# Three DRAM-to-DRAM copies are issued by SyncE instead of ScalarE in a graph kernel

**Profile.** The page is one execution under the profiler, slowest core; times in us unless marked ns, Lnnn a source line. Parts: engine busy times, 40 slices in busy tenths (PEclk is TensorE's granted clock), DMA queues, the critical chain, the costliest instruction groups (busy, mean ns, idle before and its releaser), DMA issues.

```text
span 12925.6 us, 332948 instructions
## 1 busy us (share of the span) xinstructions
PE 9330.7 (72%) x100358; PEld 7590.6 (59%) x100358; DVE 7898.6 (61%) x33887; ACT 3646.1 (28%) x10782; POOL 9136.9 (71%) x9275
## 2 busy tenths in 40 slices
PE   0788888786666666666665677767777678888887
PEld 0566666555555555555554566656667556666665
DVE  4677777658777777777776322222222377777776
ACT  0343444314444444444443000000000022222222
POOL 1677777527777777777776677767777467777776
PEclk9899999858888888888887888888888789999999
DMA  6211111235454545445455889889888511111112
GB/s 168 55 35 35 35 35 35 49 119 159 146 153 143 154 148 148 150 146 154 144 152 165 303 305 308 306 272 318 309 307 303 183 36 31 31 31 31 31 31 46
DMA packets 1141678, 1845.96 MB, mean 143 GB/s; under 512 B 514329, under 2 KB 726422, under 8 KB 1104454
## 3 DMA queue, kind: packets, MB, share of 16 engines
q1 hardware_dynamic: 427962, 1350.65, 28.9%
q0 software_dynamic: 297312, 309.50, 12.6%
q10 hardware_dynamic: 415136, 170.98, 5.3%
HBM read 1324.27 MB, written 542.05 MB: 144 GB/s over the span
## 4 chain that ended last, share of the span: by engine, by line
POOL 54%; issue 20%; PE 10%; DMA 7%; ACTq 3%; DVE 3%; ACT 2%; POOLq 1%; SPq 1%; DVEq 0%
POOL rows L551 54%; DMA rows<-table,idx_now 4%; PE bank L850 3%; PE bank L817 2%; DMA agg<-summed 2%; PE bank L790 1%; PE bank L827 1%; ACT rows L643 1%; PE bank L821 1%; ACTq L653 1%; DMA wide<-agg 1%; ACTq L650 1%; ACT wide L663 1%; ACTq L692 0%; PE bank L780 0%
## 5 line engine op out<-in xcount | busy, mean ns | idle before, releaser
L551 POOL DMA_INDIRECT rows<-table,idx_now x9175 | 9053.1, 987 | 3462.1 <-issue 3367.7
L850 PE MATMUL bank<-hot 128*128 128x196 f32 (+1 forms) x16448 | 3775.0, 358 | 1513.3 <-ACT wide L663 1295.5
L850 PEld LDWEIGHTS bank<-hot 128*128 128x128 f32 (+1 forms) x16448 | 2610.0, 190 | 1982.8 <-DVE hot L1134 1146.6
L827 PE MATMUL bank<-wide,hs 128*64 128x64 f32 (+1 forms) x60368 | 3495.2, 263 | 311.2 <-issue 120.9
L827 PEld LDWEIGHTS bank<-wide,hs 128*64 128x64 f32 x60368 | 2972.8, 148 | 802.0 <-issue 586.8
L663 ACT COPY wide<-bank 128x392 f32<-128x392 f32 x4928 | 2297.9, 484 | 2867.1 <-PE bank L850 2638.3
L1112 DVE COPY idx_now<-idx_all 128x5 int32 (+1 forms) x1835 | 344.8, 188 | 4021.3 <-DMA rows<-table,idx_now 4017.2
L1134 DVE TENSOR_SCALAR hot<-iota_row,rec 128x196 f32<-128x196 f32 x6592 | 2616.0, 397 | 0.0
L817 PE MATMUL bank<-rows,pick 128*64 128x64 f32 (+1 forms) x18350 | 1599.9, 241 | 1163.8 <-DMA rows<-table,idx_now 1159.2
L817 PEld LDWEIGHTS bank<-rows,pick 128*64 128x64 f32 x18350 | 1365.4, 152 | 1574.3 <-issue 1274.0
L1133 DVE TENSOR_SCALAR hot<-iota_row,rec 128x128 f32<-128x128 f32 x6592 | 1880.7, 285 | 44.8 <-issue 21.3
(11 more groups left out here) (144 smaller groups left out, 1667.4 us busy)
## 6 DMA issues: line engine op xcount, KB each, us to landing
wide<-a_dram SPq DMA_DIRECT2D x896, 896.0 KB
a_dram<-wide SPq DMA_DIRECT2D x128, 1792.0 KB
a_dram<-wide SPq DMA_DIRECT2D x128, 1344.0 KB
rows<-table,idx_now POOLq DMA_INDIRECT x9175
attr<-in_edge_attr ACTq DMA_DIRECT2D x126, 800.0 KB
table<-wide SPq DMA_DIRECT2D x49, 512.0 KB, 3.2
agg<-summed ACTq DMA_DIRECT2D x1210, 16.0 KB
table<-hs SPq DMA_DIRECT2D x4, 3136.0 KB, 8.8
```

Of the source, the lines that this page charges most:

```text
L551: pool.indirect_dma_start(out=rows[:, slot, k, 0:D], out_offset=None, in_=table[h], in_offset=bass.IndirectOffsetOnAxis(ap=idx_now[:, slot ...
L827: return nc.tensor.matmul(d_acc[b][half, 0:cols], hs[:, c, :], block_c, start=(c < 2), stop=(c >= NC - 2))
L850: last = nc.tensor.matmul(build[j % 2][:, t * KEYS:(t + 1) * KEYS], hot_of[:, j % RING, t, 0:P], hot_of[:, j % RING, t, P:P + KEYS], start ...
```

**Timings so far.**

- time, median of 3 runs: 12907.07 us (12902.04 to 12911.27)
- profiled execution: 12927.25 us, span 12925.6 us
- PE, PEld busy: 72%, 59%
- DVE (VectorE) busy: 61%
- ACT (ScalarE) busy: 28%
- POOL (GpSimd) busy: 71%
- mean DMA rate: 143 GB/s
- end of the setup, first gather of hop 0: 368.5 us

**Reference program.**

```python
edge_index = jnp.stack([src, dst])
h = jnp.maximum(_layernorm(x), 0.0)
x = x + _L0_gnn_ref(h, edge_index)             # plain sum over the edges
h = jnp.maximum(_layernorm(x), 0.0)
x = x + _L1_gnn_ref(h, src, dst, edge_type_8, edge_weight1, weight, h_bias, loop_weight)
h = jnp.maximum(_layernorm(x), 0.0)
x = x + _L2_gnn_ref(h, edge_index, edge_weight, W, b)    # two hops, normalized by degree
h = jnp.maximum(_layernorm(x), 0.0)
x = x + _L3_gnn_ref(h, ps_w, edge_attr_64, cj, ci, src, dst)  # edges gated by a sigmoid
```

**Patch.** SyncE issues the three copies, that of the weights first (as soon as the five small stores of padding have landed), then, when the stores of `key_nat` and `row_nat` have landed, those of the keys and the rows. ScalarE no longer issues or waits for any of this.

```diff
             sp.dma_start(row_nat.rearrange("(p j) -> p j", p=NATP), nat_hi).then_inc(nat_stored, 16)
             sp.dma_start(key_nat.rearrange("(p j) -> p j", p=NATP), nat[0]).then_inc(nat_stored, 16)
             sp.wait_ge(pads_stored, 16 * HOPS)
+            sp.dma_start(by_start[:, 2, :], overlapping(w_nat)).then_inc(starts_copied, 16)
+            sp.wait_ge(nat_stored, 32)
+            for field, of in enumerate((key_nat, row_nat)):
+                sp.dma_start(by_start[:, field, :], overlapping(of)).then_inc(starts_copied, 16)
             fast = None
             stores = 0
             for h in range(HOPS):
...
             act.dma_start(attr[:, :, :], attr_d[0, :, :, :]).then_inc(attr_in, 16)
-            act.wait_ge(nat_stored, 32)
-            for field, of in enumerate((key_nat, row_nat, w_nat)):
-                act.dma_start(by_start[:, field, :], overlapping(of)).then_inc(starts_copied, 16)
             layernorm()
```

**Predicted.** The prediction took one setup chain, VectorE waiting for ScalarE's squares behind the copies' hand-overs, to set the time: 12907 - 30.7 + about 1 (early weights copy) = 12877 us, range 12862 to 12893 us.

**Effect.** The kernel needs nearly the same time, 0.21% less.

| | before | after |
|---|---|---|
| median | 12907.92 us (12902.04 to 12919.72, 14 runs) | 12882.77 us (12865.45 to 12891.48, 14 runs) |
| ratio | | 0.9979, 95% interval 0.9971 to 0.9987 |
| profiled execution | 12927.25 us | 12872.72 us |

The kernel became 25.2 us faster (12907.92 - 12882.77). The interval of the ratio runs from 0.13% to 0.29%, which is 17 to 37 us.

The account below looks back on a forecast made before the run.

Parts of the forecast that it names:

- the squares begin at about 143.7 us: Setup, first layer norm: ScalarE, freed of the copies, begins the squares at about 143.7 instead of 174.4 us, 30.7 us less.
- the early copy of the weights costs the stores of keys and rows: Setup: the weights copy goes out before the stores of keys and rows have landed, taking back 0 to 3 us.
- The feared case: Setup: weights copy transfers ahead of the two stores, which land 34.7 us later; 12911 us; slower had a chance of 0.03.
- everything down to the first gather of hop 0 moves along: Setup after the squares: all that follows, down to the first aggregation, hangs on the chain and moves with the 30.7 us.
- the copies are done long before they are read: Gathers of records: they begin at about 262 us and find the copies done, with 45 us to spare.
- SyncE may be held to about 173 us: SyncE, table store: asked for at about 164 us, may be held to about 173 us; not needed for over 130 us.
- the table store may queue behind the copies: SyncE's queue: the table store queues behind the copies; nobody needs it until the records are there, over 130 us later.
- 12877 us, 30 us less: Whole kernel: 12907 us less 30.7 us for the squares plus about 1 us for the early weights copy.
- faster by over 0.2% with a chance of 0.61, within 0.2% with 0.36: Whole kernel: chances of 0.61 for faster by over 0.2%, 0.36 for within 0.2%, 0.03 for slower.
- The path to slower that was named: Setup: weights copy gets ahead of the stores, 12907 + 34.7 - 30.7 = 12911 us; slower had a chance of 0.03.

**Why the prediction was right.**

Main cause: in the old kernel ScalarE was held by handing over two copies of 17,600 short records, 29.32 and 30.39 us, while VectorE had asked it for the squares of the first layer norm. VectorE stood idle for 36.21 us ahead of its next step; in the changed kernel for 5.49 us. With the copies left on ScalarE but placed behind its two layer-norm steps the wait fell to 5.50 us and the kernel took 28.8 us less (ratio 0.9977, 0.9968 to 0.9986); with two more copies ahead of those steps the wait was 96.08 us and the kernel took 58.3 us more. Of the 30.7 us that the wait fell, 1.3 us are ScalarE's table load, which before came between the hand-overs and the squares (173.14 us, 1.28 us) and afterwards was done at 1.26 us.

- Said: the squares begin at about 143.7 us instead of 174.4 us, and 30.7 us go. They began at 141.5 us, at the moment they were asked for; the 2.2 us to 143.7 are stores issued 3.5 us earlier, less the 1.3 us by which they took longer. The wait fell by 30.7 us. Right to the tenth.
- Said: the early copy of the weights costs the stores of keys and rows, on the same chain, 0 to 3 us. They took 27.1 us instead of 25.8 us; with the weights sent last, 25.9 us. Right, 1.3 us. The feared case, in which the copy holds the stores back by 34.7 us, didn't occur.
- Said: everything down to the first gather of hop 0 moves along. From the issue of the second store to that gather it took 29.4 us less (252.2 against 281.6 us). Right.
- Said: the copies are done long before they are read. They had landed at 195.1 us and the gathers began at 260.4 us, 65 us later; 45 us were forecast, because the head start of the weights was not counted.
- Said: SyncE may be held to about 173 us, and the table store may queue behind the copies. Here the step missed. The hand-over of the last copy ended at 162.7 us, so the store was issued in time, at 162.76 us; but the store's own hand-over then took 29.36 us, so that SyncE was free only at 192.1 us, and its data landed at 162.8 + 39.8 = 202.6 us. It cost nothing, since the first gather from the table came at 335.7 us.
- Said: 12877 us, 30 us less. Measured 12882.77 us, 25.2 us less (17 to 37 us by the interval). The sum forecast a gain 5 us larger than the median's, and it lies within the interval. The trace shows 29.4 us gained up to the first gather of hop 0 and not where the other 4 us went; the two other kernels that free ScalarE gained 28.8 and 31.3 us, so the scatter of the runs, which spanned 26 us for the changed kernel, is the likely reason, though not a shown one.
- Said: faster by over 0.2% with a chance of 0.61, within 0.2% with 0.36. The median is 0.21% faster and the interval, 0.13% to 0.29%, holds 0.2%, so which side of that bound the kernel lies on is not settled. The path to slower that was named gives 12911 us, which would itself have been within 0.2%.

**What to carry to other kernels.**

An issue of a transfer isn't free: one with thousands of short pieces, queued behind another such, held the engine that issued it for nearly as long as the one ahead still needed (22.7 to 50.5 us here). Read the duration of the ACTq and SPq rows, and where an engine that computes is held while another waits for it, either let an idle engine issue or put the issue behind the work that is waited for; here both gave the same within the noise. Check what the new issuer owes next, and don't expect its hand-overs to keep their length: they follow the DMA engines' load (29.32 us became 50.52 us when the other engine's copy of the weights ran beside it).

One more such hold stands in the setup and wasn't touched. In the kernel before:

```profile
28.36 51.03 SPq L360 DMA_DIRECT2D cj_sb<-in_cj  x3
```

The first of these three loads, of 43 KB, held SyncE for 50.27 us behind larger loads in its queue. VectorE had finished keys and rows at 77.95 us, and SyncE issued their stores only at 86.5 and 86.9 us, after that hold and 17 further small transfers. So at most about 9 us more lie on the same chain; no run tried to take them out.

**What the runs showed of the hardware.**

The first long copy of a queue was handed over in about 0.6 us each time, even with the other engine's copy in flight (0.60 us on ScalarE's queue while SyncE's weights were under way). The next long one was held, and was let go 3.0 to 3.9 us before the copy directly ahead of it in its own queue had landed, in all fifteen such hand-overs of the six kernels. The landing times come from the DMA issues; in the kernel before:

```profile
by_start<-key_nat ACTq DMA_DIRECT2D x1, 8800.0 KB, 33.3
by_start<-row_nat ACTq DMA_DIRECT2D x1, 8800.0 KB, 63.4
```

In the changed kernel, where SyncE issues them:

```profile
by_start<-in_w_nat SPq DMA_DIRECT2D x1, 8800.0 KB, 52.0
by_start<-row_nat SPq DMA_DIRECT2D x1, 8800.0 KB, 61.8
table<-hs SPq DMA_DIRECT2D x1, 3136.0 KB, 39.8
```

Seven of the fifteen:

| kernel | hand-over | ended, us | copy ahead landed, us |
|---|---|---|---|
| before | rows, behind keys | 142.7 | 146.0 |
| before | weights, behind rows | 173.1 | 176.8 |
| changed | keys, behind weights | 133.3 | 136.4 |
| changed | table store, behind rows | 192.1 | 195.1 |
| weights on SyncE, keys and rows on ScalarE | rows, behind keys | 163.0 | 166.4 |
| ScalarE, layer norm first | weights, behind rows | 228.5 | 232.4 |
| SyncE, weights last | rows, behind keys | 143.1 | 147.0 |

So the hold belongs to the queue of one issuing engine, and its length is what is left of the copy ahead. The Trainium skill, "Perfetto Trace Analysis", section "DMA Instruction — HWDGE (DVE, Sync)", describes the issuing side as held until all descriptors of a transfer have been generated, with the DMA engines starting early when there are more than fit the buffer. The table is compatible with that, 23 to 51 us for a copy that took 0.6 us to hand over with no other ahead of it in its queue; that the generation of descriptors is what waits, no row here shows.
